# First key and value weights loaded and split by halves, first context block rounded chunk by chunk

### What is the reference?

```python
def _L0_xattn_ref(q, k, v, attention_mask, Wq, bq, Wk, bk, Wv, bv, Wo, bo):
    qm = _split_heads(q @ Wq.T + bq)
    km = _split_heads(k @ Wk.T + bk)      # k = v = ctx_1024, (32, 257, 512)
    vm = _split_heads(v @ Wv.T + bv)
    scores = jnp.einsum('bnlh,bnph->bnlp', qm, km) / np.sqrt(HEAD_DIM)
    scores = jnp.where(mask, scores, MASK_FILL)
    out = jnp.einsum('bnlp,bnph->bnlh', softmax(scores), vm)
    return out @ Wo.T + bo

x = x + _L0_xattn_ref(_layernorm(x), ctx_1024, ctx_1024, mask, Wq, bq, Wk, bk, Wv, bv, Wo, bo)
x = x + _L0_attn_ref(_layernorm(x), ...)
x = x + _L0_ffn_ref(_layernorm(x), ...)
```

### Which lines change?

The key weights are loaded in two halves of two chunks each, the second behind the first context block; the value weights follow half by half, each as soon as the key half in its place has been split. VectorE splits the first key half before it normalises x, and takes the remainder of the first context block chunk by chunk, with the split of the second half in between. ScalarE rounds the first context block before it copies the transposed x, and signals every chunk. TensorE's first key block waits for each chunk by itself. `moments` and `normed` are the two parts of `norm`.

```diff
@@ -184,7 +184,9 @@
         s_shT, s_shTc, s_sd, s_sy, s_ss = (sem(n) for n in ("shared_hT", "shared_hT_copied", "shared_down", "shared_added", "shared_stored"))
 
 
-        s_cn, s_wq, s_wk, s_wv, s_ctl, s_wrest = (sem(n) for n in ("cn_in", "wq_in", "wk_in", "wv_in", "ctl_in", "wrest_in"))
+        s_cn, s_wq, s_ctl, s_wrest = (sem(n) for n in ("cn_in", "wq_in", "ctl_in", "wrest_in"))
+        s_wk, s_wv = ([sem(f"w{n}{i}_in") for i in range(2)] for n in "kv")
+        s_high0, s_low0 = sem("first_ctx_chunks_high"), sem("first_ctx_chunks_low")
         s_ctx = [sem(f"ctx_in{i}") for i in range(2)]
         s_xa, s_xr = sem("xa_in"), sem("xr_in")
         s_pad, s_padtok, s_pads = sem("pad_set"), sem("pad_tokens_set"), sem("pad_stored")
@@ -337,7 +339,7 @@
             sp.dma_start(xa[:, :], x_rows[0:P, :]).then_inc(s_xa, 16)
             sp.dma_start(cn[:, :], d.const).then_inc(s_cn, 16)
             sp.dma_start(colb[:, :, :], d.colb).then_inc(s_cn, 16)
-            sp.dma_start(raw[:, :, :], d.wk).then_inc(s_wk, 16)
+            sp.dma_start(raw[:, 0:2, :], d.wk[:, 0:2, :]).then_inc(s_wk[0], 16)
 
             def load_ctx(t, b, first=False):
 
@@ -350,12 +352,14 @@
                 sp.dma_start(mu8[par][:, :], src.partition_broadcast(P)).then_inc(s_ctx[par], 16)
 
             load_ctx(0, 0, True)
+            sp.dma_start(raw[:, 2:4, :], d.wk[:, 2:4, :]).then_inc(s_wk[1], 16)
             sp.dma_start(wq[:, :, :], d.wq).then_inc(s_wq, 16)
             load_ctx(0, 1, True)
             sp.dma_start(ctl[:, :, :], d.ctxlast).then_inc(s_ctl, 16)
 
-            sp.wait_ge(s_wkd, 1)
-            sp.dma_start(raw[:, :, :], d.wv).then_inc(s_wv, 16)
+            for i in range(2):
+                sp.wait_ge(s_wkd, i + 1)
+                sp.dma_start(raw[:, 2 * i:2 * i + 2, :], d.wv[:, 2 * i:2 * i + 2, :]).then_inc(s_wv[i], 16)
             sp.wait_ge(s_pad, 2)
             sp.wait_ge(s_padtok, 1)
             for j in range(NT):
@@ -533,12 +537,14 @@
                 wait(act, s_kv, 6 * (n - 1))
                 for c in range(DC):
                     ins = nc.scalar.activation(ch[b % 2][:, c, :], craw[b % 2][:, c, 0:S1], ACT.Identity, bias=nl[b % 2][:, c:c + 1])
+                    if type(t) is int and n == 0 and c < DC - 1:
+                        ins.then_inc(s_high0, 1)
                 ins.then_inc(s_ch, 1)
 
 
+            high(0, 0)
             act.wait_ge(s_pt, 1)
             nc.scalar.copy(xat[:, :, :], sc_ps[0][:, :].rearrange("p (c n) -> p c n", c=DC)).then_inc(s_pte, 1)
-            high(0, 0)
 
             def exps(b, n, gs):
 
@@ -675,20 +681,39 @@
             V.tensor_scalar(d.dump[:, :], pidx, PADTOK, None, ALU.add)
             V.tensor_scalar(pad[:, :, 0], pidx.to_broadcast([P, E]), PADTOK, None, ALU.add).then_inc(s_padtok, 1)
             V.tensor_copy(kt[:, :, S1], colb[:, 1, :])
-            norm(xa, xa, 0, s_pre)
-            dve.wait_ge(s_wk, 16)
-            V.tensor_copy(wkh[:, :, :], raw[:, :, :])
+            def first_low(c):
+                if c < DC - 1:
+                    dve.wait_ge(s_high0, c + 1)
+                else:
+                    dve.wait_ge(s_ch, 1)
+                V.scalar_tensor_tensor(cl[0][:, c, :], craw[0][:, c, 0:S1], nl[0][:, c:c + 1], ch[0][:, c, :].bitcast(F32),
+                                       ALU.add, ALU.subtract).then_inc(s_low0 if c < DC - 1 else s_cl, 1)
+
+            halved = [slice(2 * i, 2 * i + 2) for i in range(2)]
+            moments(xa)
+            dve.wait_ge(s_wk[0], 16)
+            V.tensor_copy(wkh[:, halved[0], :], raw[:, halved[0], :])
             dve.drain()
-            V.tensor_tensor(wkl[:, :, :], raw[:, :, :], wkh[:, :, :].bitcast(F32), ALU.subtract).then_inc(s_wkd, 1)
+            V.tensor_tensor(wkl[:, halved[0], :], raw[:, halved[0], :], wkh[:, halved[0], :].bitcast(F32), ALU.subtract).then_inc(s_wkd, 1)
+            normed(xa, xa, 0, s_pre)
             negate_last(0, 0)
             dve.drain()
-            low(0, 0)
+            first_low(0)
+            dve.wait_ge(s_wk[1], 16)
+            V.tensor_copy(wkh[:, halved[1], :], raw[:, halved[1], :])
+            first_low(1)
+            dve.drain()
+            V.tensor_tensor(wkl[:, halved[1], :], raw[:, halved[1], :], wkh[:, halved[1], :].bitcast(F32), ALU.subtract).then_inc(s_wkd, 1)
+            first_low(2)
+            first_low(3)
             masks(0, 0)
-            dve.wait_ge(s_wv, 16)
-            V.tensor_copy(wvh[:, :, :], raw[:, :, :])
-            dve.drain()
-            V.tensor_tensor(wvl[:, :, :], raw[:, :, :], wvh[:, :, :].bitcast(F32), ALU.subtract).then_inc(s_wvd, 1)
-            negate_last(0, 1)
+            for i in range(2):
+                dve.wait_ge(s_wv[i], 16)
+                V.tensor_copy(wvh[:, halved[i], :], raw[:, halved[i], :])
+                dve.drain()
+                V.tensor_tensor(wvl[:, halved[i], :], raw[:, halved[i], :], wvh[:, halved[i], :].bitcast(F32), ALU.subtract).then_inc(s_wvd, 1)
+                if i == 0:
+                    negate_last(0, 1)
             pre_q(0)
 
             def scaled(t, b):
@@ -937,7 +962,6 @@
 
             pe.wait_ge(s_cn, 32)
             pre_t(0)
-            pe.wait_ge(s_wkd, 1)
 
             def last_values():
                 pe.wait_ge(s_ctl, 16)
@@ -959,7 +983,8 @@
                 n = BT * t + b
                 carried = (front or b == 0) and (b > 0 or prev)
                 h, lo = ch[b % 2], cl[b % 2]
-                if k == 0 and front:
+                first = type(t) is int and n == 0
+                if k == 0 and front and not first:
                     wait(pe, s_ch, n + 1)
                     wait(pe, s_cl, n + 1)
                 if k < 4 and front:
@@ -970,6 +995,13 @@
                     out = kv_ps[k % 2][:, 0:S1]
                     for c in range(DC):
                         w = slice(k * P, (k + 1) * P)
+                        if first and k == 0:
+                            pe.wait_ge(s_wkd, c // 2 + 1)
+                            if c < DC - 1:
+                                pe.wait_ge(s_low0, c + 1)
+                            else:
+                                pe.wait_ge(s_ch, 1)
+                                pe.wait_ge(s_cl, 1)
                         mm(out, wkh[:, c, w], h[:, c, :], start=c == 0, stop=False)
                         mm(out, wkh[:, c, w], lo[:, c, :], start=False, stop=False)
                         last = mm(out, wkl[:, c, w], h[:, c, :], start=False, stop=c == DC - 1)
@@ -977,7 +1009,7 @@
                 if b == 0 and k == 4 and type(t) is int and t == 0:
                     pe.wait_ge(s_wq, 16)
                     pre_q(0)
-                    pe.wait_ge(s_wvd, 1)
+                    pe.wait_ge(s_wvd, 2)
                 if b == 2 and k == 0 and type(t) is int and t == 0:
                     pe.wait_ge(s_vlsb, 1)
                 if k >= 4 and front:
```

### What does the profiler show before the change?

How to read it: one execution, slowest core, us unless ns; L and a number is a source line. 1 busy time by engine, 2 the same in 40 slices (tenths; PEclk the granted TensorE clock), 3 DMA queues, 4 the chain that set the end, 5 groups by cost and what they waited for, 6 DMA issues and landing times. The chain is left out here.

```text
span 1286.9 us, 31742 instructions
## 1 busy us (share of the span) xinstructions
PE 1224.3 (95%) x9830; PEld 924.4 (72%) x9831; DVE 735.3 (57%) x1509; ACT 594.7 (46%) x1184; POOL 395.8 (31%) x312
## 2 busy tenths in 40 slices
PE   5999999999999999999999799999999999999993
PEld 4887788787887887878876347766777676667661
DVE  4445665756656657566557745556555556655550
ACT  2443433433434434334342165566655656656551
POOL 0002012030030120300303324566654656756442
PEclk9999999999999999999999999999999999999997
DMA  6732110210201102101011277999999999999986
GB/s 222 290 112 50 44 44 19 69 36 12 76 20 51 38 19 70 36 27 53 10 55 63 74 265 247 317 325 332 304 301 282 310 324 337 348 284 317 261 235 106
DMA packets 67369, 205.44 MB, mean 160 GB/s; under 512 B 16063, under 2 KB 18495, under 8 KB 56912
## 3 DMA queue, kind: packets, MB, share of 16 engines
q1 hardware_dynamic: 43392, 159.78, 34.4%
q0 software_dynamic: 23888, 44.40, 16.4%
HBM read 177.32 MB, written 37.03 MB: 167 GB/s over the span
## 5 line engine op out<-in xcount | busy, mean ns | idle before, releaser
L457 POOL TENSOR_TENSOR rstd<-vep,half 128x1 f32<-128x1 f32 x32 | 20.8, 650 | 546.6 <-DVE vep L632 546.6
L973 PE MATMUL bank<-ch,wkh 128*128 128x256 f32 x512 | 157.9, 308 | 11.1 <-DVE cl L651 7.6
L557 ACT ACTIVATE kt<-bank,colb 128x256 f32<-128x256 f32 x128 | 60.7, 474 | 224.1 <-PE bank L975 224.1
L1534 DVE TENSOR_TENSOR gul<-wgu,guh 128x2048 fp32r<-128x2048 f32 x54 | 123.9, 2294 | 56.4 <-ACT guh L1450 56.3
L1641 PE MATMUL ebank<-guh,xth 128*128 128x512 f32 x380 | 154.8, 407 | 1.3 <-DVE xtl L1539 0.8
L1378 POOL DMA_INDIRECT xg<-xn_rows,ig x95 | 124.6, 1312 | 89.7 <-issue 64.7
L1643 PE MATMUL ebank<-guh,xtl 128*128 128x512 f32 x380 | 149.0, 392 | 0.0
L1642 PE MATMUL ebank<-gul,xth 128*128 128x512 f32 x380 | 148.3, 390 | 0.0
L975 PE MATMUL bank<-ch,wkl 128*128 128x256 f32 x512 | 145.7, 285 | 0.0
L974 PE MATMUL bank<-cl,wkh 128*128 128x256 f32 x512 | 145.6, 284 | 0.0
L1671 PE MATMUL ebank<-wd,ht 128*128 128x512 f32 x292 | 134.3, 593 | 0.8 <-ACT ht L1435 0.8
(11 more groups left out here) (242 smaller groups left out, 2455.2 us busy)
## 6 DMA issues: line engine op xcount, KB each, us to landing
wgu<-in_egu SPq DMA_DIRECT2D x54, 1024.0 KB, 8.3
wd<-in_edn SPq DMA_DIRECT2D x54, 512.0 KB, 6.3
sgu<-in_egu SPq DMA_DIRECT2D x17, 1024.0 KB, 9.2
craw<-in_ctx SPq DMA_DIRECT2D x32, 514.0 KB, 3.2
sdn<-in_edn SPq DMA_DIRECT2D x17, 512.0 KB
wqkv<-in_wqkv SPq DMA_DIRECT2D x1, 3072.0 KB, 18.3
second_sums<-x1b SPq DMA_DIRECT2D x9, 256.0 KB, 4.0
xa<-in_x SPq DMA_DIRECT2D x8, 256.0 KB, 2.9
```

The lines of the kernel that those rows point to most:

```text
L973: mm(out, wkh[:, c, w], h[:, c, :], start=c == 0, stop=False)
L1534: V.tensor_tensor(gul[par][:, :, :], wgu[w][:, :, :], guh[par][:, :, :].bitcast(F32), ALU.subtract).then_inc(s_w["gu_low"], 1)
```

### What were the times without the change?

| what | us |
|---|---|
| median of 3 runs (lowest, highest) | 1288.37 (1285.55, 1289.27) |
| the profiled execution's own time | 1288.79 |
| its span | 1286.9 |
| TensorE busy in the span | 1224.3 (95%) |
| VectorE busy | 735.3 (57%) |
| ScalarE busy | 594.7 (46%) |
| x transposed on TensorE, start | 7.64 |
| value weights' remainder, start and duration | 22.17, 2.29 |
| first value matmul, start | 28.05 |

### Did it help?

Change in run time: -0.2%.

| | before | after |
|---|---|---|
| median of 22 runs each, us (lowest, highest) | 1288.38 (1285.25, 1290.67) | 1285.31 (1282.16, 1287.60) |
| the profiled execution's own time, us | 1288.79 | 1282.16 |
| its span, us | 1286.9 | 1280.2 |

The ratio of the times is 0.998, with a 95% interval of 0.9974 to 0.9987: 3.1 us less by the medians, 1.7 to 3.3 us by the interval. The two profiled executions lie 6.6 us apart, more than twice as much as the medians; where that comes from is taken up with the experiments.

The account below looks back on a forecast made before the run. TensorE, 95% busy, was held at the start by the split of its first operands. A first key block 3.8 us earlier, partly given back (3.2, or 4.5), became 3.4 us off: 1288.4 - 3.4 = 1285.0 us, range 1282.4 to 1287.8.

Parts of the forecast that it names:

- The head as the place that counts: Start of the kernel: TensorE waits 7.61 us for its first operands; the first key block would end 3.8 us earlier.
- Everything behind is chained to TensorE: All work after the first key block follows TensorE, 95% busy, so an earlier start carries to the end; 3.4 us taken off.
- The landings and the split by halves: Key weight halves land at 7.4 and 11.1 us; first chunk ready about 11.15, chunks 2 and 3 at 13.85 and 14.25.
- What slow matmuls give back: Early key matmuls at 0.21 us instead of 0.12 return some head start: q's projection 3.2 us earlier, not 3.8.
- a second case, 4.5 us: If broken work before the unbroken stretch also counts towards the quickening of key matmuls, q's projection starts 4.5 us earlier.
- More low-clock stretches elsewhere as the way to a loss: Further stretches of 0.21 us matmuls, about 1.5 us each; three would end at 1289.5 us; chance of slower 0.06.

### Why was the prediction right, and where it was off?

The main cause, measured: TensorE's first key block stopped waiting for the whole of its operands, so q's projection started 3.05 us earlier (24.57 to 21.52 us; 3.08 us in a second pair of profiles), and all that stands behind it moved along. The median fell by 3.07 us, from 1288.38 to 1285.31; 1285.0 was predicted, in the range of 1282.4 to 1287.8.

- The head as the place that counts: right. Before, TensorE idled 7.61 us for the last context remainder. With the waits by chunk alone, the weights whole as before, q's projection started at 22.74 us and the kernel took 1285.72 us against 1287.72 of the kernel before beside it. With the half weights but all operands awaited first, it started at 22.44 us, of which about 1.1 us is owed to matmuls that happened to quicken early; that kernel's time, 1286.88 us, cannot be told from no change by its interval.
- Everything behind is chained to TensorE: right. Holding the first key block back until the value weights were split moved q's projection by 6.05 us against before, and the time by 5.52 us (3.7 to 7.7 us). Against the changed kernel the shift was 9.10 us at q's projection and still 9.12 us at about 730 us. Extra busy work ahead of the transposition moved q's projection and the median by -4.92 and -4.86 us (-4.1 us by the means).
- The landings and the split by halves: nearly right. The first half was cast at 7.86 us (predicted landing 7.4), and the first chunk was multiplied at 11.66 us (predicted 11.15). Chunk 2, the first that needs the second weight half, started at 14.38 us, predicted 13.85, so the first key block ended at 15.79 us and not at 15.1: it came 3.25 us earlier than before (19.04 us), not 3.8.
- What slow matmuls give back: there as forecast, but the size too large. The first key matmuls run at 0.21 us each and later ones at 0.12. The prediction let that step come as long after the unbroken work begins as before, so that 0.6 us of the head start would be lost again (3.8 to 3.2); 0.2 us were lost (3.25 to 3.05) in the first pair of profiles. The step comes at no fixed time: the first matmul with the short duration started at 19.17 us in one execution of the changed kernel and at 20.29 us in another, with the same unbroken start at 14.4 us. The two errors, 0.55 us at the end of the first key block and 0.4 us here, nearly cancelled by luck: 3.2 us was expected and 3.05 measured at q's projection. The 3.4 us taken off in the end leaned towards a second case, 4.5 us, in which the broken work before counts too; that size did not occur.
- That the step does not hang on the unbroken work alone, and that the whole cost of the slow matmuls can be had back, was shown by 22 unused matmuls ahead of the transposition: all key matmuls then went at 0.12 us, and q's projection came 1.87 us earlier than with the change alone.
- More low-clock stretches elsewhere as the way to a loss: they are there, but did not side with either kernel. One of 3.4 us near 40 us made both profiles of the kernel before longer by about 1.6 us and was in neither of the changed kernel's, which is part of why the first profiled spans lie 6.7 us apart; over 26 and 22 timed runs the mean granted clock is 0.9899 and 0.9900.

The Trainium skill, "TensorE: Matmul & The Clock Gate", Part 1, says that the default state is throttled and that activity releases it, at a point that varies from run to run. The traces agree: the step varied by 1.1 us in one and the same program, and earlier unused work brought it forward.

### What carries over to other kernels?

Where the first matmuls wait for several operands that one engine prepares in turn, let them wait chunk by chunk: that alone, without touching the loads, brought 1.83 of the 3.05 us at q's projection and 2.0 us of time. Read the expected gain at a point behind which the busiest engine runs unbroken, not at its first matmul: here 4.68 us at the first matmul were 3.05 us at q's projection. A gain of a quarter of a per cent needs medians of many runs; two single profiles overstated it by a factor of two.

### What did the runs show of the hardware?

- The first key matmuls of 256 columns start 0.213 us apart and later 0.119 us, which fits the two levels of 1.2 and 2.4 GHz (256 / 0.213 us = 1.20 columns per ns, 256 / 0.119 us = 2.15). The granted clock of the window from 12 to 25 us of the kernel before reads 1.00 all the same, so the slow start has to be read from the spacing of the matmuls.
- After TensorE had run unbroken for over 20 us, the clock of the kernel before fell to 0.50 at 38.9 us, 0.8 us after the first key matmul behind the 32 narrow ones of the last value column (128x32), with no idle time in the records (20.00 us busy of 20), and again at 39.5 us, as long behind that matmul, in its second profile. Both profiles of the changed kernel had the same narrow matmuls and kept 1.00, so these alone do not bring it about; the cause is not shown.
- Equal programs do not get equal landings: the same first half of the key weights was ready to cast at 7.86, 7.97 and 8.44 us in kernels that are alike up to there, and the whole key weights at 9.08 and 9.81 us in two executions of the kernel before.
